# Attention, depthwise convolution and group norm: shifted copies made by VectorE, one unit with a store buffer of its own, and stores issued a unit ahead of the reloads

## The diff under test

The three DMAs a block that filled `Tlow` are gone from ScalarE's queue. VectorE makes the shifted copies instead, in two parts of a block, three copies each: the first after the third piece of `T`, the second after the block's fourth or fifth tile. Unit 1 of each image is normalised into a buffer of its own, `staged`, so that its place can be loaded as soon as it is normalised. The other stores are issued one unit ahead of the wait for the store before. The logits of a new image's first 16 rows move from tile 0 to tile 1 of the second block, with their turning (tile 3 instead of 1) and the addition on VectorE. GpSimd waits before unit 3 and unit 9 until a block's shifted copies are there, and before unit 6 until the next image's last probabilities are. The loops of SyncE and GpSimd are unrolled.

```diff
-FIRST_LOGITS = (0, 0, 0)
+FIRST_LOGITS = (0, 1, 0)
+STAGED = 1
+LAG = 1
+AFTER_SHIFT, AFTER_PROBS = (3, 9), 6
-TURN = ((1, 5), (1, 5), (1, 6))
-SHIFT_AFTER = (3, 3, 4)
+TURN = ((1, 5), (3, 5), (1, 6))
+        staged = sb("staged", [P, HROWS * W])
+        def normalised(j, u):
+            return staged[:, :] if u == STAGED else place(j, u)
# SyncE
-                for q in range(STEPS):
-                    for u in (2 * q, 2 * q + 1):
-                        until(sp, norm_done, UNITS * (2 * i + j) + u + 1)
-                        sp.dma_start(unit(out, 2 * i + j, u), place(j, u)).then_inc(stored[j * UNITS + u], 16)
-                    for u in (2 * q, 2 * q + 1):
-                        if reload:
-                            until(sp, stored[j * UNITS + u], 16 * (i + 1))
-                            load(2 * i + j + 2, j, u)
+            def reload(i, j, u):
+                if u == STAGED:
+                    until(sp, norm_done, UNITS * (2 * i + j) + u + 1)
+                else:
+                    until(sp, stored[j * UNITS + u], 16 * (i + 1))
+                load(2 * i + j + 2, j, u)
+            def store_and_reload(i, j):
+                store(i, j, 0)
+                reload(i, j, STAGED)
+                reload(i, j, 0)
+                store(i, j, STAGED)
+                for u in range(2, UNITS):
+                    store(i, j, u)
+                    if u >= 2 + LAG:
+                        reload(i, j, u - LAG)
+                for u in range(UNITS - LAG, UNITS):
+                    reload(i, j, u)
# GpSimd, in the loop over the units
+                    if u in AFTER_SHIFT and b < B - 1:
+                        pool.wait_ge(low_ready, 2 * (BLOCKS * (b + 1) + AFTER_SHIFT.index(u) + 2))
+                    if u == AFTER_PROBS and b < B - 1:
+                        pool.wait_ge(probs_ready, BLOCKS * (b + 2))
+                    if u == STAGED:
+                        until(pool, stored[(1 - j) * UNITS + STAGED], 16 * ((b + 1) // 2))
# ScalarE
-                        if n == SHIFT_AFTER[kb] and fronted(t + 1):
-                            shift_probs(t + 1, (k + 1) % BLOCKS, (k + 1) % 2)
# VectorE
+            def shift_probs(t, k, part):
+                kb, buf = k % BLOCKS, k % 2
+                split = sum(GROUPS[kb][:2])
+                dve.wait_ge(t2_copied, T2G * t + 2 * part + 2)
+                low = Tlow[:, buf, :]
+                def shifted(dx, first, end, top, src, row):
+                    n = (end - first) * TW - 2
+                    at = (first + row) * TW + dx
+                    window = T[src:src + top, buf, :, :].rearrange("p y x -> p (y x)")[:, at:at + n]
+                    return nc.vector.tensor_copy(low[dx // 2 * 2 * NP:dx // 2 * 2 * NP + top, first * TW:first * TW + n], window)
+                first, end = (0, split - 1) if part == 0 else (split - 1, WINDOWS[kb] - 1)
+                shifted(1, first, end, 2 * NP, 0, 1).then_inc(shift_step, 1)
+                shifted(2, first, end, NP, 2 * NP, 0)
+                dve.wait_ge(shift_step, 2 * t + part + 1)
+                shifted(0, first, end, NP, 2 * NP, 0).then_inc(low_ready, 1)
# VectorE, order in a block (kb: the block in its image)
-                    front(add_l0, m, mb, 0)
+                    if kb != 1:
+                        front(add_l0, m, mb, 0)
...
+                    if kb == 1:
+                        front(add_l0, m, mb, 0)
                     finish_tile(0)
...
                     copy_ahead(2)
+                    shift_ahead(0)
                     copy_ahead(3)
                     front(add_l0, m, mb, 1)
                     finish_tile(3 + (kb == 2))
+                    shift_ahead(1)
                     front(subtract_max, m, 1)
```

More of the change, by code:

```diff
@@ L153, in build @@
         t2_done, t2_copied = sem("t2_done"), sem("t2_copied")
-        low_in = [sem(f"low_in{k}") for k in range(2)]
+        shift_step, low_ready = sem("shift_step"), sem("low_ready")
         sq_done = sem("sq_done")
@@ L246, in _ @@
                 if u == 2:
-                    sp.wait_ge(low_in[0], 48)
+                    sp.wait_ge(low_ready, 2)
                 if u >= 4 and u % 2 == 0:
@@ L250, in _, with store, store_all @@
                 load(1, 1, u)
-            def store_and_reload(i, j, reload):
-                for q in range(STEPS):
-                    for u in (2 * q, 2 * q + 1):
-                        until(sp, norm_done, UNITS * (2 * i + j) + u + 1)
-                        sp.dma_start(unit(out, 2 * i + j, u), place(j, u)).then_inc(stored[j * UNITS + u], 16)
-                    for u in (2 * q, 2 * q + 1):
-                        if reload:
-                            until(sp, stored[j * UNITS + u], 16 * (i + 1))
-                            load(2 * i + j + 2, j, u)
[L266 to L272, removed]
+            def store(i, j, u):
+                until(sp, norm_done, UNITS * (2 * i + j) + u + 1)
+                sp.dma_start(unit(out, 2 * i + j, u), normalised(j, u)).then_inc(stored[j * UNITS + u], 16)
+            def reload(i, j, u):
+                if u == STAGED:
+                    until(sp, norm_done, UNITS * (2 * i + j) + u + 1)
+                else:
[12 more added lines that the diff above has]
+                    reload(i, j, u)
+            def store_all(i, j):
+                for u in range(UNITS):
+                    store(i, j, u)
+            for i in range(PAIRS - 1):
+                for j in range(2):
+                    store_and_reload(i, j)
+            for j in range(2):
+                store_all(PAIRS - 1, j)
             for u in range(2 * UNITS):
@@ L315, in normalise @@
                     h = SPANS[u][2]
-                    at_u = place(j, u)
-                    nc.gpsimd.tensor_scalar(at_u, at_u, aff[:, 2, h:h + 1], aff[:, 4, h:h + 1],
-                                            ALU.mult, ALU.add).then_inc(norm_done, 1)
[L320 to L324, removed]
+                    if u in AFTER_SHIFT and b < B - 1:
[4 more added lines that the diff above has]
+                        until(pool, stored[(1 - j) * UNITS + STAGED], 16 * ((b + 1) // 2))
+                    nc.gpsimd.tensor_scalar(normalised(j, u), place(j, u), aff[:, 2, h:h + 1], aff[:, 4, h:h + 1],
+                                            ALU.mult, ALU.add).then_inc(norm_done, 1)
+            for b in range(B):
                 normalise(b, b % 2)
@@ L475, in finish @@
                 if n == 0:
-                    until(pe, low_in[k % 2], 48 * (RING // 2 * i + k // 2 + 1))
+                    until(pe, low_ready, 2 * (RING * i + k + 1))
                 low_taps(k, n, 0)
@@ L569, in exponent @@
                 nc.scalar.activation(E[:, :, :], E[:, :, :], ACT.Exp).then_inc(exp_done, 1)
[L571 to L578, removed]
             def square(k, n, at):
@@ L618, in _ @@
             take_pos(2)
-            shift_probs(0, 0, 0)
             def body(i):
@@ L873, in _ @@
                 copy_probs(0, 0, g, 0)
+            for part in range(2):
+                shift_probs(0, 0, part)
             def body(i):
@@ L894, in copy_ahead, with shift_ahead @@
                             copy_probs(t + 1, (k + 1) % RING, g, PASS * i + BEFORE[k])
+                    def shift_ahead(part):
+                        if fronted(t + 1):
+                            shift_probs(t + 1, (k + 1) % RING, part)
                     def finish_tile(n):
```

## The program it belongs to

```python
x: (16, 256, 96, 96) float32;  16 prototypes, 8 groups
xp   = x + resize(pos_embed)
q    = xp @ q_w.T + q_b;   k, v = prototypes @ k_w.T + k_b, prototypes @ v_w.T + v_b
attn = softmax(q @ k.T / 16)                       # 16 probabilities a pixel
o    = (attn @ v) @ out_w.T + out_b                # back to (b, c, h, w)
bn   = batch_norm(depthwise_conv3x3(o, dw_w))
y    = o + gelu(bn) + x
out  = group_norm(y, 8 groups) * gn_g + gn_b
```

## The kernel as it stood

| what | before |
|---|---|
| profiled execution | 1237.07 us, span 1235.2 us |
| TensorE matmuls, busy | 983.6 us (80%), mean granted clock 0.922 |
| ScalarE / VectorE / GpSimd, busy | 809.6 us (66%) / 743.3 us (60%) / 348.8 us (28%) |
| SyncE's queue (x in, results out) | 307.42 MB, 71.8% of 16 engines' span |
| ScalarE's queue (`Tlow`) | 14.75 MB, 5.8% of 16 engines' span |
| one DMA of `Tlow`, issue to landing | 6.5 to 7.0 us |

### One profiled run, no edit

One profiled execution on the slowest core, in us unless ns is written; L12 is line 12 of the kernel. 1 busy time (PEld: TensorE's weight loads), 2 busy tenths in 40 slices (PEclk: granted clock), 3 DMA queues, 4 the chain that ended last, 5 costly groups with the idle time before them and its releaser, 6 DMA issues.

```text
span 1235.2 us, 19586 instructions
## 1 busy us (share of the span) xinstructions
PE 983.6 (80%) x7200; PEld 378.7 (31%) x7200; DVE 743.3 (60%) x1515; ACT 809.6 (66%) x1152; POOL 348.8 (28%) x323
## 2 busy tenths in 40 slices
PE   5689798787968878797797878879787988878770
PEld 5433233222323322232232223323232322323220
DVE  2567667565756656575575657657565765656650
ACT  0058767586866767586585858668576866767770
POOL 2000512406051240604205060330506042060706
PEclk9889999898999989899898989989898998889995
DMA  9480487987878699687878879787897878789737
GB/s 341 159 309 12 147 291 255 284 291 248 293 266 284 250 301 295 227 299 234 299 250 297 291 241 293 242 303 263 293 304 240 292 248 300 251 292 303 266 110 306
DMA packets 62199, 323.36 MB, mean 262 GB/s; under 512 B 9120, under 2 KB 10400, under 8 KB 61856
## 3 DMA queue, kind: packets, MB, share of 16 engines
q1 hardware_dynamic: 57504, 307.42, 71.8%
q10 hardware_dynamic: 4608, 14.75, 5.8%
HBM read 156.40 MB, written 150.99 MB: 249 GB/s over the span
## 4 chain that ended last, share of the span: by engine, by line
issue 72%; POOL 24%; POOLq 3%
POOL ring L317 24%; POOLq L305 3%; POOL Tlow L284 0%; POOLq L73 0%; POOL ring L281 0%; POOL bnw L295 0%; POOLq L321 0%; POOL ring L279 0%; POOL bnw L292 0%; POOL bnw L297 0%; POOL T L288 0%; POOL ring L282 0%; POOL Z L285 0%; POOL T L289 0%; POOL A L280 0%
## 5 line engine op out<-in xcount | busy, mean ns | idle before, releaser
L615 ACT ACTIVATE acc_ps<-acc_ps,gb,gs 128x1024 f32<-128x1024 f32 (+1 forms) x288 | 335.4, 1165 | 329.3 <-PE acc_ps L460 211.9
L452 PE MATMUL acc_ps<-T,Wt 128*128 128x512 f16 (+1 forms) x1728 | 478.2, 406 | 1.2 <-DVE T L817 0.7
L834 DVE SCALAR_TENSOR_TENSOR ring<-acc_ps,ring 128x1024 f32<-128x1024 f32 (+1 forms) x288 | 347.1, 1205 | 61.4 <-PE acc_ps L467 59.5
L317 POOL TENSOR_SCALAR ring<-ring,aff 128x1536 f32<-128x1536 f32 x192 | 309.2, 1630 | 3.6 <-issue 3.6
L593 ACT ACTIVATE junk<-ring 128x1024 bf16<-128x1024 f32 (+1 forms) x288 | 298.5, 1037 | 0.9 <-DVE ring L834 0.9
L408 PE MATMUL lg_ps<-ring,A 128*32 128x384 f32 x1536 | 175.7, 583 | 114.6 <-DMA ring<-in_x 109.8
L307 POOL TENSOR_TENSOR aff<-gst 128x2 f32<-128x2 f32 x16 | 3.1, 195 | 861.1 <-DVE gst L848 861.1
L452 PEld LDWEIGHTS acc_ps<-T,Wt 128*128 128x128 f16 x1728 | 143.9, 98 | 291.3 <-issue 149.2
L460 PE MATMUL acc_ps<-Tlow,Wt 64*128 64x512 f16 x576 | 194.2, 406 | 28.1 <-DMA Tlow<-T 28.1
L467 PE MATMUL acc_ps<-T,Wt 64*128 64x512 f16 x576 | 183.1, 398 | 24.2 <-ACT acc_ps L615 23.6
L756 DVE TENSOR_TENSOR Ls<-lg_ps,L 128x384 f32<-128x384 f32 x96 | 53.6, 558 | 236.4 <-PE lg_ps L408 236.3
(11 more groups left out here) (106 smaller groups left out, 477.8 us busy)
## 6 DMA issues: line engine op xcount, KB each, us to landing
ring<-in_x SPq DMA_DIRECT2D x192, 768.0 KB, 6.2
out<-ring SPq DMA_DIRECT2D x192, 768.0 KB, 8.8
Tlow<-T ACTq DMA_DIRECT2D x48, 103.1 KB, 7.0
Tlow<-T ACTq DMA_DIRECT2D x48, 100.0 KB, 6.6
Tlow<-T ACTq DMA_DIRECT2D x48, 96.9 KB, 6.5
ring<-in_pos SPq DMA_DIRECT2D x1, 4096.0 KB, 15.4
ring<-in_kwT SPq DMA_DIRECT2D x1, 256.0 KB, 2.8
ring<-in_vwT SPq DMA_DIRECT2D x1, 256.0 KB, 3.0
```

Source lines behind the costliest of these rows:

```text
L317: nc.gpsimd.tensor_scalar(at_u, at_u, aff[:, 2, h:h + 1], aff[:, 4, h:h + 1], ALU.mult, ALU.add).then_inc(norm_done, 1)
L452: nc.tensor.matmul(acc, Wt[:, h * PASSES + dx, :], T[:, k % 2, 1 + y0:1 + y0 + rows, 1 + x0 + dx:1 + x0 + dx + cols], start=dx == 0 and no ...
L615: return nc.scalar.activation(flat, flat, ACT.Gelu, bias=gb[:, h:h + 1], scale=gs[:, h:h + 1])
L834: nc.vector.scalar_tensor_tensor(out=v, in0=acc.rearrange("p a (y x) -> p (a y) x", x=COLS)[:, 0:TILE_ROWS[k % BLOCKS], :], scalar=1.0, in ...
```

## A guess before measuring

TensorE was taken to pace the steady part, waiting mostly for transfers; 60 (x) + 18 (clock) + 23 (copies) + 9 (ScalarE) - 30 (VectorE) = 80 us gained, so 1150 us, with 1095 to 1205 in 8 of 10 cases.

## Timing with the edit

Change in run time: -6.5%.

The changed kernel takes 1151.44 us, the median of four runs (1147.12 to 1159.45), against 1230.89 us; the ratio is 0.9354, with a 95% interval of 0.9278 to 0.943. The profiled execution spans 1151.5 us (1235.2 before), and its mean granted clock is 0.963 instead of 0.922.

A forecast was written before the change was run, and what follows sets the result against it.

The forecast's parts named there:

- Waits for x: TensorE's waits for x before the logits, 109.8 us: 60 us of them taken as gained by earlier loads.
- those for the copies: TensorE's waits for the shifted copies, 28.1 us: 23 us of them taken as gained.
- those for ScalarE: TensorE's 22.1 us of waits for the Gelu on ScalarE: 9 us gained, as its queue loses its issues.
- the loads and their clock: Earlier loads cutting TensorE's waits for x, 60 us, plus some 18 us of granted clock after those waits.
- the 18 us of restarts: TensorE's slower clock after each long wait: 15 restarts at 1.2 us, some 18 us gained.
- VectorE's charge of 30 us: Cost charged for tiles that VectorE releases later because it gets 288 copies: 30 us.
- logits a tile later counted as a help: In an image's second block, unit 0's and unit 1's loads come earlier and are asked for a tile later; no separate size.
- the rests hold next to nothing up: GpSimd's rests were said to hold nothing that a queue still busy could have moved; no size given.
- the forecast's reason for the remainder: Remaining waits stay because 18.9 MB an image at about 320 GB/s is 59 us, and little moves while means are made.
- An estimate of 0.57 us for some 1,600 elements: One shifted copy within SBUF on VectorE, at about 0.26 ns an element; 164 us in all.
- about 907: VectorE's total busy time with the copies: from 743 to about 907 us, still below the span.
- The strongest way to the other side: Copies at the PSUM rate, 1.15 us each, 332 us: VectorE paces at about 1255 us; slower by over 1% given 0.06.

## Review

### Why the prediction was right, and which of its steps were not

**The main cause.** The kernel gained 79 us in two portions. The first is the transfers of the shifted copies: with the copies on VectorE and nothing else changed the kernel took 1184.07 us, and with no copies at all 1185.21 us, 50 and 45 us under the kernel before in the same rounds (1234.06 and 1230.0). The second appears only where stores run ahead and GpSimd rests: with the rests taken out of the changed kernel it took 1177.82 us, with the old order of stores put back 1179.76 us, with both in place 1151.44 us. The chain of stores and loads was the pace: from one image's means to the next one's it was 72.4 us, and the last of the twelve loads that follow the means landed after 72.9. In the changed kernel that load lands after 62.5 us, and VectorE's crowding beside GpSimd is next, so either remedy alone brought little over the copies alone. Both of the kernels with one remedy also have the logits a tile later, which cost 11 us in the finished kernel; without them either might bring more, which was not tried.

**Right: the time, the direction, and that transfers were what TensorE waited for.** Forecast were 1150 us and a range of 1095 to 1205 us. Waits for x fell by 49.5 us (60 forecast), those for the copies by 28.1 (23 forecast), those for ScalarE by 18.5 (9 forecast, 22.1 to 3.6), and TensorE's busy time, where the clock shows, by 33.4 (18 forecast). New waits for VectorE took back some 49 us between the waits of the steady part, 29.0 before and 77.6 after, where 30 were charged. Each term but the first was too small, the costs too, and the errors cancelled: 49.5 + 28.1 + 18.5 + 33.4 - 48.6 is 80.9 us, against a forecast sum of 80 (the two profiled executions differ by 83.7). That the sum came out so near is luck.

**Wrong: which part of the change would bring it.** The forecast put 78 of its 80 us on the loads and their clock, and made the copies worth about nothing alone (23 + 9 - 30). The loads with the later logits, but with copies still sent by DMA and without rests, gave 1202.28 us, 32 us under 1234.06: waits for x fell from 109.8 to 30.9 us, but waits for the copies rose from 28.1 to 67.3, since TensorE, no longer held up by x, came to them before they had landed (they took 8.5 us from issue to landing in the block where most of the wait stands, and 9.2 before). Nor did the clock follow the waits for x, as the 18 us of restarts assumed: TensorE was busy 987.3 us there, against 983.6 before. The copies alone gave 50 us. Two terms were mis-sized. The copies' transfers got no share in the pace of the loads, but without them the last load landed 70.1 instead of 72.9 us after the means. And VectorE's charge of 30 us fits neither order: with the old order of stores its extra work, 960.3 us busy with the copies against 739.9 us without any, cost nothing that can be seen (1184.07 against 1185.21 us), as TensorE would have waited for the loads in any case (126.9 us for x without any copies, 72.2 with them on VectorE); in the finished kernel it is 48.6 us.

**Wrong: logits a tile later counted as a help.** Without them the changed kernel took 1140.29 us, 11 us less. They do remove a wait of about 3 us at these logits, but TensorE's waits for VectorE's addition of x are 26.4 us with them and 2.7 without, and the scaling of the probabilities meets GpSimd (1,016 against 762 ns). That the new place of the additions on VectorE is what shifts these was argued from the traces and not tried by itself.

**Right that the rests hold next to nothing up, and missing what they give.** With the rests the loads of an image land at most 1 us later after the means than without them (the last after 62.5 and 62.2 us). The 60.3 us of waits for x that remain with them, and that are gone without them, come from TensorE: with the rests it comes to the third batch of logits after the means at 29.0 us, when the fourth load lands, and without them at 33.9 us, held up by VectorE (139.0 us of waits for it instead of 80.4), when that load has been there since 28.1. So the forecast's reason for the remainder, the bytes of an image at the rate of the full stretches, fits: 59 us were reckoned, and from the first load's issue to the last one's landing it is 56 us. What the rests give stood in no term of the sum: 26 us, seen in TensorE's busy time (978.1 to 950.2 us) and not in its waits, which add up to 142.3 and 144.3 us.

**Right for a copy alone.** An estimate of 0.57 us for some 1,600 elements was made, and the median is 568 ns. The mean is 671 ns, since three copies that meet GpSimd take 4.01 us instead of 1.74. VectorE was busy 919.7 us in all, where about 907 were forecast. The Trainium skill, "GPSIMD Engine Reference", section "Key points", says that GpSimd shares its SBUF interfaces with VectorE and that they contend when VectorE is in a two-port mode or reads two tensors from SBUF. The trace agrees: the copies went from 1.74 to 4.01 us for three, and the scaling, which reads two such tensors, from 0.74 to 1.61 us. The strongest way to the other side, copies at the rate of those from PSUM (1.15 us each), did not come; nor do its own numbers give the 1255 us that it named, as 743 + 332 is 1,075 us of VectorE, less than the span.

**Open.** Running ahead and the buffer of unit 1 were not tried apart, nor rests with copies by DMA, nor rests and stores ahead in a kernel without copies. How the 45 us of the copies' transfers divide between direct waits (those for the copies and for ScalarE's queue, 51.7 us before, 7.2 us without copies) and the shorter step of the chain (11.3 to 10.9 us a pair) isn't settled either, as waits for x grew by 17 us when the others went and TensorE's busy time fell by 22.

### What to carry to other kernels

When a chain of transfers paces a kernel, small transfers that another engine can replace may cost real time (here 5.8% of the DMA engines' time cost 45 us of 1230), and the engine that takes them over can pay from time in which everybody waits anyway, as VectorE did here under the old order of stores; leave the work out once to see the ceiling. A wait that goes can uncover another: with earlier loads alone the waits for the copies rose by 39 us, although each was as quick as before. Then look for who comes next: a second remedy can be worth 2% or nothing, depending on whether the third is there, so undo parts one at a time in the finished kernel. One part of a change that gains can still cost: here the logits a tile later, 11 us.

### What the runs showed of the hardware that was not expected

A copy within SBUF on VectorE that meets GpSimd's normalising took up to 1.89 us in the changed kernel instead of 0.57, and GpSimd's own 1,536 elements took 1,866 ns on average without rests against 1,648 with them. Both engines lose.

Equal waits did not cost TensorE equal time. In the kernel without rests its waits add up to 142.3 us and it is busy 978.1 us; with rests 144.3 and 950.2 us. Without rests the waits stand close together (2.13 us of work in 5, granted clock 0.84 and then 0.81, and still 0.79 after 570 us), and the mean granted clock is 0.934 to 0.938 in its four runs, against 0.957 to 0.963 with rests. So the clock is where the difference shows.

Copies that start at an odd 16-bit column were no slower: 583 ns for 32 partitions shifted by one column, 595 ns for the 16 partitions shifted by none or two, of 1,698 elements each. The Trainium skill, "Vector Engine (DVE) Microarchitecture Reference", section "Performance modes — why throughput varies by op and dtype", says that 4-byte alignment makes no difference, for one source in the modes 2×_2P and 4×_2P among others; the trace agrees with these two numbers, and which mode the copies ran in no run shows.
